# Layer 0 of a graph kernel: a fill on another queue, a new order of gathers and scatters, and eight merge buffers

## The chip, the cores and the metric

One core of a Trainium2 chip runs the whole program in one launch. The metric is the device time of an execution in microseconds (us). Engines are called TensorE (PE), VectorE (DVE), ScalarE (ACT), GpSimd (POOL) and SyncE (SP). SyncE and ScalarE can issue plain transfers, each on a queue of its own (q1 and q10 in the trace); GpSimd issues indirect ones (q0). All queues share 16 DMA engines.

## The reference

Four graph layers run one after the other on 100000 nodes of 32 features and 25000 edges, each on the normalized input, each added to it. The change touches only layer 0, an attention over edges grouped by their source node:

```
h = relu(layernorm(x))
msg[e]   = sum over 4 taps s of basis[e,s] * (h[dst[e]] @ weight[tap(e,s)])
alpha[e] = leaky_relu((h @ root)[src[e]] . a1 + msg[e] . a2)
ex[e]    = exp(alpha[e] - max of alpha over the edges of src[e])
out[n]   = sum of msg[e]*ex[e] over src[e]=n / (sum of ex[e] + 1e-16) + (h @ root)[n] + bias
x = x + out
```

Layers 1 to 3 are a segment maximum, a relational layer and a graph convolution with a gradient gate.

## The kernel before

Edges lie 128 x 196, and a group is 4 columns, 512 edges; there are 49 groups (NG). Layer 0 (`first_layer`) goes over them once.

Its start. SyncE loads edges, attributes and some 50 small pieces of weights (`load`, L410), many in rows of 128 bytes. VectorE clears a block of empty rows, and SyncE writes it 49 times over the table `softmax` in memory (L440, 53312 KB): four slots for each node, each a running sum of 32 values, a denominator and a maximum. Behind that SyncE stores transposed keys (L444); from these it spreads the key rows of each group to all partitions (`spread_keys`, L226), which VectorE compares with each edge's own key (L764).

The loop. Per group, GpSimd gathers x of both ends of each edge: 8 indirect DMAs (`gather_x`), for the first 16 groups (LEAD0) ahead of the loop. VectorE, TensorE and ScalarE normalize, multiply by the taps (`weigh`), score, and sum the edges of one node within a column into `part`. A column's sums are then merged with the table: GpSimd gathers the old state (`gather_state`, L493, one DMA a column), VectorE and ScalarE rescale and add (`merge`, `merge_end`, the last step L716), GpSimd scatters the new state (`scatter_state`, L498). The columns go in two pairs with a buffer each, and a node may come again in the next group, so a pair's gather waits until its scatter has landed.

The order. Each engine runs its instructions in the order written. VectorE's `body(g)` has the first half of the group's taps, the merge of pair 0 of group g - LAG0, the second half, and the merge of pair 1 of group g - LAG0; LAG0 is 2 and `part` has two buffers. After the last group LAG0 bodies have only merges. GpSimd's turn for a group is: gather pair 0, two x gathers, gather pair 1, two x gathers, scatter pair 0, two x gathers, scatter pair 1, two x gathers; the x gathers are those of group g + 16, so the last 16 turns have none. GpSimd's first state gather waits for the fill (`s_zero`).

Of the kernel before, what the change touches and what calls it, by code (L numbers as in the profile page):

```python
# [41 lines left out]
LN_EPS = EPS * F * F * F  # L42
LN_GAIN = float(F) ** 0.5

LAG0 = 2
LEAD0 = 16

PER_R1 = 5
# [35 lines left out]
def along(ap, n):  # L84
    return ap.unsqueeze(1).to_broadcast([ap.shape[0], n, ap.shape[1]])
# [204 lines left out]
def first_layer(nc, t, M):  # L290

    with ExitStack() as ctx:
# [50 lines left out]
        masked = sb("masked", [P, G, P])  # L343
        less = sb("less", [P, G])
        V = sb("V", [P, G, F + 1])
        part = [sb(f"part{u}", [P, G, W]) for u in range(2)]
        old = [sb(f"old{q}", [P, 2, W]) for q in range(2)]
        new = [sb(f"new{q}", [P, 2, W]) for q in range(2)]
        gaps = sb("gaps", [P, 2, 2])
# [36 lines left out]
        @block.sync  # L386
        def _(sp):
            def load_edges(to, flat, signal):
                for lo, hi in ((0, 112), (112, P - 1)):
                    sp.dma_start(to[lo:hi], flat[T * lo:T * hi].rearrange("(p t) -> p t", t=T)).then_inc(signal, 16)  # L390
                sp.dma_start(to[P - 1:P, 0:LAST], flat[T * (P - 1):E].rearrange("(p t) -> p t", p=1)).then_inc(signal, 16)

            sp.wait_ge(s_fill, 1)
            for k in ("src", "dst"):
                load_edges(M.node[k], t[k], s_node)
            for k, name in (("src", "src"), ("dst", "dst"), ("type", "edge_type_86")):
                load_edges(keyI[k], t[name], s_idx)
            pairs = t["edge_attr_2"]
            for lo, hi in ((0, 112), (112, P - 1)):
                sp.dma_start(attr[lo:hi, :, :], pairs[T * lo:T * hi, :].rearrange("(p t) d -> p t d", t=T)).then_inc(s_attr, 16)  # L400
            sp.dma_start(attr[P - 1:P, 0:LAST, :], pairs[T * (P - 1):E, :].rearrange("(p t) d -> p t d", p=1)).then_inc(s_attr, 16)

            sp.wait_ge(s_wz, 1)
            w0 = t["L0_gnn_weight"].rearrange("k f o -> f k o")
            root = t["L0_gnn_root_weight"]
            w1 = t["L1_gnn_W1"]
            row = lambda a: a.rearrange("(a f) -> a f", a=1).to_broadcast([P, F])

            def load(dst, src):
                sp.dma_start(dst, src).then_inc(s_w, 16)  # L410
                n_weights[0] += 1

            for i in range(G):
                b = slice(F * i, F * i + F)
                load(taps0[b, :, :], w0)
                load(rootw[b, :], root)
                load(M.ROOT[b, b], root)
                load(M.SLB[b, b], t["L2_gnn_self_loop_weight"])
                load(M.W3B[b, b], t["L3_gnn_W"])
                j, c = i // 2, slice(HID * (i % 2), HID * (i % 2) + HID)  # L420
                load(M.W1S[b, j, c], w1[0:F, :])
                load(M.W1D[b, j, c], w1[F:2 * F, :])
                load(M.W1E[b, j, c], w1[2 * F:3 * F, :])
                for n, a in enumerate((t["L2_gnn_A1_w"], t["L2_gnn_A2_w"])):
                    load(a12[:, n, i, :], a)
            for i in range(2):
                b = slice(HID * i, HID * i + HID)
                load(M.b1col[b, :], t["L1_gnn_b1"].rearrange("(f a) -> f a", a=1))
                load(M.W2B[b, F * i:F * i + F], t["L1_gnn_W2"])
                load(att[:, i, :], row(t["L0_gnn_att_weight"][F * i:F * i + F]))  # L430
            load(M.bias0[:, :], row(t["L0_gnn_bias"]))
            load(M.b2row[:, :], row(t["L1_gnn_b2"]))
            load(M.a1row[:, :], row(t["L2_gnn_A1_b"]))
            load(M.a2row[:, :], row(t["L2_gnn_A2_b"]))
            load(M.b3row[:, :], row(t["L3_gnn_b"]))
            load(M.WCR[0:REL, 0:NB], t["L2_gnn_w_comp"])
            load(M.WCR[0:REL, NB:NB + F], t["L2_gnn_rel_emb"])

            sp.wait_ge(s_empty, 1)
            sp.dma_start(M.softmax.rearrange("(p a r) w -> p a (r w)", p=P, a=NT // P // CR),  # L440
                         along(empty_rows[:, :, :, :].rearrange("p r k w -> p (r k w)"), NT // P // CR)).then_inc(s_zero, 16)
            sp.wait_ge(s_kc, 2)
            for n, k in enumerate(("src", "dst", "type")):
                sp.dma_start(M.keyT[k].rearrange("(h a) p -> a h p", h=2), kT[:, n, :, :]).then_inc(s_kt, 16)  # L444
            sp.wait_ge(s_kt, 48)

            def keys_and_clears(g, u, i):
                sp.wait_ge(keys_free, g + 1)
                sp.nop(nofuse=True)
                spread_keys(sp, M, "src", keys, u, g, keys_in)  # L450
                clear_rows(sp, M, (M.maxes,), g, cleared)

            each_group(keys_and_clears)
            sp.wait_ge(cleared, 16 * NG)

        @block.gpsimd
        def _(pool):
# [29 lines left out]
            def start_x(g):  # L487
                wait(pool, x_in[g % 2], 16 * 2 * G * (g // 2))
                pool.nop(nofuse=True)
# [6 lines left out]
            def scatter_state(g, pair):  # L496
                for j in pair:
                    nc.gpsimd.indirect_dma_start(out=slots(M.softmax, SLOTS), out_offset=rows_at(M.softmax_at, G * g + j),  # L498
                                                 in_=new[j // 2][:, j % 2, :], in_offset=None).then_inc(state_out[j], 16)

            pool.wait_ge(s_node, 16 * 2 * PARTS)
            for g in range(LEAD0):
                start_x(g)
                gather_x(g, range(2 * G))
            pool.wait_ge(s_at, 1)
            pool.wait_ge(s_zero, 16)
            for g in range(NG):
                more = g + LEAD0 < NG
                ahead = lambda a, b: gather_x(g + LEAD0, range(a, b)) if more else None
                if more:  # L510
                    start_x(g + LEAD0)
                for n in range(2):
                    wait(pool, state_out[2 * n], 16 * g)
                    wait(pool, state_out[2 * n + 1], 16 * g)
                    pool.nop(nofuse=True)
                    gather_state(g, (2 * n, 2 * n + 1))
                    ahead(2 * n, 2 * n + 2)
                for n in range(2):
                    pool.wait_ge(merged, 2 * g + n + 1)
                    pool.nop(nofuse=True)  # L520
                    scatter_state(g, (2 * n, 2 * n + 1))
                    ahead(4 + 2 * n, 6 + 2 * n)
            for j in range(G):
                pool.wait_ge(state_out[j], 16 * NG)

# [1 line left out]
        def _(act):  # L527
# [4 lines left out]
            def body(g, u, i):  # L532
# [8 lines left out]
                    norm.take_root(act, g + 1)  # L541
                if live(g - 1):
                    act.wait_ge(sums_ready, g)
                    nc.scalar.activation(part[1 - u][:, :, 0:F + 1], psV[:, :, :], ACT.Copy).then_inc(part_ready, 1)
                if live(g + 1):
                    norm.relu(act, g + 1)
                    act.wait_ge(hT_psum, g + 2)
# [3 lines left out]
                if live(g):  # L551
# [2 lines left out]
                        last = nc.scalar.activation(diag[:, j, :], M.ident[:, :], ACT.Copy, scale=alpha[:, j:j + 1])  # L554
                    last.then_inc(diag_ready, 1)

            norm.square(act, 0)
            norm.take_root(act, 0)
            norm.relu(act, 0)
# [62 lines left out]
        def _(dve):  # L622
# [72 lines left out]

            s = Steps(dve, s_dve)

            def merge(pair, g, v):
                mine = part[v][:, 2 * pair:2 * pair + 2, :]
                o, n = old[pair], new[pair]  # L700
                for j in (2 * pair, 2 * pair + 1):
                    dve.wait_ge(state_in[j], 16 * g + 16)
                dve.wait_ge(part_ready, g + 1)
                s.done(nc.vector.tensor_tensor(n[:, :, MAX], o[:, :, MAX], mine[:, :, MAX], ALU.max))
                s.sync()
                s.done(nc.vector.tensor_tensor(gaps[:, 0, :], o[:, :, MAX], n[:, :, MAX], ALU.subtract))
                nc.vector.tensor_tensor(gaps[:, 1, :], mine[:, :, MAX], n[:, :, MAX], ALU.subtract).then_inc(gaps_ready, 1)

            def merge_end(pair, g, v):
                mine = part[v][:, 2 * pair:2 * pair + 2, :]  # L710
                o, n = old[pair], new[pair]
                dve.wait_ge(fade_ready, 2 * g + pair + 1)
                s.done(nc.vector.tensor_tensor(kept[:, :, :], o[:, :, 0:F + 1], rep(fade[:, 0, :], F + 1), ALU.mult))
# [20 lines left out]
            def body(g, u, i):  # L734
# [5 lines left out]
                if live(g - 1):  # L740
                    dve.wait_ge(spread_ready, g)
                    s.done(nc.vector.tensor_tensor(masked[:, :, :], off[:, :, :], psA[:, :, :], ALU.add))
                    s.sync()
                    s.done(nc.vector.reduce_max(part[1 - u][:, :, MAX], masked[:, :, :], AX.X))
                    s.sync()
                    nc.vector.tensor_tensor(less[:, :], alpha[:, :], part[1 - u][:, :, MAX], ALU.subtract).then_inc(less_ready, 1)
                if live(g):
                    weigh(g, u, 1)
                if live(g - 1):
                    dve.wait_ge(ex_ready, g)  # L750
                    nc.vector.tensor_tensor(V[:, :, 0:F], msg[1 - u][:, :, 0:F], rep(V[:, :, F], F), ALU.mult).then_inc(V_ready, 1)
                if live(g - LAG0):
                    merge(0, g - LAG0, u)
                if live(g + 1):
                    norm.sum_squares(dve, g + 1)
                if live(g - LAG0):
                    merge_end(0, g - LAG0, u)
                if live(g + 1):
                    norm.scale(dve, s, g + 1)
                if live(g):  # L760
# [14 lines left out]
                                                   ALU.mult, ALU.max).then_inc(alpha_ready, 1)  # L775
                    dve.wait_ge(keys_free, g + 3)
                if live(g - LAG0):
                    merge(1, g - LAG0, u)
                    merge_end(1, g - LAG0, u)

            nc.vector.sem_inc(keys_free, 2)
            dve.wait_ge(x_in[0], 16 * 2 * G)
# [1338 lines left out]
```

## Time and profile before

| | us |
|---|---|
| median of 3 runs | 5039.71 (5032.54 to 5040.48) |
| profiled execution | 5033.25 |
| its span, first to last instruction | 5031.1 |
| layer 0, to its last scatter's issue | 1145.41 |
| first gather of layer 1 | 1150.58 |

| engine | busy over the span | share |
|---|---|---|
| GpSimd | 3704.8 | 74% |
| VectorE | 3158.5 | 63% |
| TensorE | 1897.7 | 38% |
| ScalarE | 1211.5 | 24% |

The shares are means over layers with different limits; the rows below are from layer 0, but for one group from layer 3, where two queues meet. A timeline row has the start and duration of an instruction, its engine, line and operation, and in brackets how long the engine stood idle before it and what ended that. SPq and ACTq are the issues of transfers.

### The profile page before, as it was taken

What the parts mean: (1) busy time and instruction counts of PE and PEld (TensorE: products, weight loads), DVE (VectorE), ACT (ScalarE), POOL (GpSimd) and SP (SyncE); (2) the same over time, 40 slices, a digit from 0 to 9 for tenths busy, and PEclk for the clock granted to TensorE, in tenths of its full rate; (3) what the DMA queues carried; (4) which work ended last, traced back from release to release, by engine and by line L of the source; (5) the groups of instructions that cost most, each with busy time, mean ns of one, the idle gap of its engine ahead of it and who ended that gap; (6) DMA issues with size and microseconds to landing.
All of it is one profiled execution on the core that took longest, in us unless ns stands there. A gap on an engine that the chain in (4) does not pass through costs nothing. (4 is left out here: it accounts for less than half of the span.)

```text
span 5031.1 us, 31801 instructions
## 1 busy us (share of the span) xinstructions
PE 1897.7 (38%) x6434; PEld 1290.7 (26%) x6434; DVE 3158.5 (63%) x8218; ACT 1211.5 (24%) x2584; POOL 3704.8 (74%) x3172
## 2 busy tenths in 40 slices
PE   1366555661222222226666664333333222222220
PEld 0133322331111111113333332332232122222210
DVE  3477777884555555547666665776775566666665
ACT  0123222331222222212222222222221222222212
POOL 7577777446777777767777776777777788888864
PEclk7677788885555555556666666555555555555555
DMA  7622222223333333323333333455554444444448
GB/s 302 233 78 78 78 81 85 84 62 98 100 99 97 95 98 99 100 62 66 63 64 64 63 64 58 119 131 134 115 117 91 101 114 101 107 110 98 98 89 322
DMA packets 395774, 530.10 MB, mean 105 GB/s; under 512 B 248521, under 2 KB 281210, under 8 KB 380858
## 3 DMA queue, kind: packets, MB, share of 16 engines
q1 hardware_dynamic: 108458, 283.02, 16.3%
q0 software_dynamic: 166208, 97.04, 15.1%
q10 hardware_dynamic: 120912, 148.02, 9.2%
q14 instruction: 145, 1.19, 0.1%
q8 instruction: 51, 0.84, 0.1%
HBM read 337.20 MB, written 190.62 MB: 105 GB/s over the span
## 5 line engine op out<-in xcount | busy, mean ns | idle before, releaser
L1243 POOL DMA_INDIRECT sums<-e_part,sum_at x392 | 675.2, 1722 | 202.4 <-issue 110.4
L1218 PE MATMUL e_psV<-e_V,e_same 128*128 128x33 f32 x1176 | 288.2, 358 | 715.0 <-ACT e_part L1938 454.3
L1218 PEld LDWEIGHTS e_psV<-e_V,e_same 128*128 128x128 f32 x1176 | 262.3, 287 | 776.1 <-issue 750.7
L1243 POOL DMA_INDIRECT square_sums<-e_part,square_at x196 | 384.5, 1962 | 80.7 <-issue 57.3
L1377 PE MATMUL e_psB<-e_WB,e_hT 128*128 128x512 f32 x392 | 325.9, 928 | 303.9 <-DVE e_prod L1441 303.9
L585 PE MATMUL e_psX<-e_WB,e_hT 128*128 128x425 f32 x392 | 250.8, 731 | 257.0 <-DVE e_prod L724 233.8
L498 POOL DMA_INDIRECT softmax<-e_new,softmax_at x196 | 193.5, 987 | 183.0 <-DVE e_new L716 132.0
L286 PE MATMUL e_psT<-ident,e_h 128*128 128x128 f32 x294 | 106.6, 430 | 575.2 <-ACT e_h L1926 208.9
L286 PE MATMUL e_psT<-ident,H 128*128 128x128 f32 x98 | 33.7, 448 | 751.3 <-ACT H L279 751.3
L257 ACT ACTIVATE e_sq<-e_diff 128x256 f32<-128x256 f32 x147 | 61.2, 416 | 925.3 <-DVE e_diff L252 925.3
L888 POOL DMA_INDIRECT maxes<-e_new,max_at x196 | 224.4, 1145 | 75.9 <-issue 60.1
L1760 POOL DMA_INDIRECT e_R<-sums,src_half x196 | 226.2, 1154 | 71.9 <-issue 43.6
L983 DVE TENSOR_TENSOR e_new<-e_old,kept 128x66 f32<-128x66 f32 x98 | 22.8, 233 | 387.4 <-DMA e_old<-maxes,max_at 387.4
L1909 POOL DMA_INDIRECT e_CS<-sums,src_half x196 | 199.6, 1019 | 68.9 <-issue 48.8
L1336 POOL DMA_INDIRECT e_MX<-maxes,node_src x196 | 194.8, 994 | 71.9 <-issue 48.5
L484 POOL DMA_INDIRECT X<-in_x_dram,node_src x196 | 192.4, 981 | 67.9 <-issue 65.5
L883 POOL DMA_INDIRECT e_old<-maxes,max_at x196 | 191.4, 977 | 69.1 <-issue 58.5
L1911 POOL DMA_INDIRECT e_RD<-sums,node_dst x196 | 198.1, 1011 | 59.7 <-issue 53.6
L484 POOL DMA_INDIRECT X<-in_x_dram,node_dst x196 | 196.4, 1002 | 59.8 <-issue 57.6
L877 POOL DMA_INDIRECT e_ST<-softmax,node_src x196 | 190.9, 974 | 66.3 <-issue 59.1
L877 POOL DMA_INDIRECT e_ST<-softmax,node_dst x196 | 191.9, 979 | 59.7 <-issue 59.4
L1336 POOL DMA_INDIRECT e_MX<-maxes,node_dst x196 | 191.3, 976 | 59.7 <-issue 57.3
(306 smaller groups left out, 7267.3 us busy)
## 6 DMA issues: line engine op xcount, KB each, us to landing
H<-softmax ACTq DMA_DIRECT2D x33, 1632.0 KB, 7.3
softmax<-H SPq DMA_DIRECT2D x1, 53312.0 KB, 145.1
e_nA<-maxes ACTq DMA_DIRECT2D x33, 1584.0 KB, 8.0
maxes<-zeros SPq DMA_DIRECT2D x49, 1056.0 KB, 6.1
sums<-zeros SPq DMA_DIRECT2D x49, 528.0 KB, 5.1
e_keys<-keyT_src SPq DMA_DIRECT2D x98, 256.0 KB, 3.7
e_keys<-keyT_dst SPq DMA_DIRECT2D x98, 256.0 KB, 3.3
d_S<-square_sums SPq DMA_DIRECT2D x17, 792.0 KB, 8.4
```

What stands on the lines that cost most here:

```text
L484: nc.gpsimd.indirect_dma_start(out=M.X[:, side, c, :], out_offset=None, in_=t["x"], in_offset=rows_at(M.node[("src", "dst")[side]], c)).th ...
L498: nc.gpsimd.indirect_dma_start(out=slots(M.softmax, SLOTS), out_offset=rows_at(M.softmax_at, G * g + j), in_=new[j // 2][:, j % 2, :], in_ ...
L585: nc.tensor.matmul(psX[j % 2][0][:, 0:cut], hT[:, 1, :], w[:, 0:cut], start=True, stop=True)
L877: nc.gpsimd.indirect_dma_start(out=ST[u][:, j, :, :].rearrange("p k w -> p (k w)"), out_offset=None, in_=M.softmax, in_offset=rows_at(M.no ...
L888: nc.gpsimd.indirect_dma_start(out=slots(M.maxes, SLOTS), out_offset=rows_at(M.max_at, G * g + j), in_=new[j // 2][:, j % 2, :], in_offset ...
L1218: last = nc.tensor.matmul(psV[:, j, :], same[:, j, :], V[:, j, 0:width], start=True, stop=not first)
L1243: nc.gpsimd.indirect_dma_start(out=sums, out_offset=rows_at(at, G * g + j), in_=part[g % 2][:, j, :], in_offset=None, compute_op=ALU.add). ...
L1336: return nc.gpsimd.indirect_dma_start(out=MX[u][:, j, :, :].rearrange("p k w -> p (k w)"), out_offset=None, in_=M.maxes, in_offset=rows_at ...
L1377: nc.tensor.matmul(psB[j % 2][:, :, :].rearrange("p f b -> p (f b)"), hT[:, 0, :], WB2[:, j, :, :].rearrange("p f b -> p (f b)"), start=Tr ...
L1760: return nc.gpsimd.indirect_dma_start(out=R[u][:, j, :], out_offset=None, in_=slots(M.sums, 2), in_offset=rows_at(M.src_half[0], G * g + j))
L1909: return nc.gpsimd.indirect_dma_start(out=CS[u][:, j, :], out_offset=None, in_=slots(M.sums, 2), in_offset=rows_at(M.src_half[1], G * g + j))
L1911: return nc.gpsimd.indirect_dma_start(out=RD[u][:, j - G, :, :].rearrange("p k w -> p (k w)"), out_offset=None, in_=M.sums, in_offset=rows ...
```

## The change

LAG0 is 8, and `part` has eight buffers. The fill of `softmax` goes out on ScalarE's queue as soon as the empty rows are ready. GpSimd gathers the state of group 0 before the loop; in the loop each pair's scatter is followed by x gathers, and then by the same pair's gather for the next group, which waits for that scatter. The x gathers of groups 16 to 48 are spread evenly over four places in each of the first 39 turns.

```diff
-LAG0 = 2
+LAG0 = 8
...
-        part = [sb(f"part{u}", [P, G, W]) for u in range(2)]
+        part = [sb(f"part{u}", [P, G, W]) for u in range(LAG0)]
...
-            sp.wait_ge(s_empty, 1)
-            sp.dma_start(M.softmax.rearrange("(p a r) w -> p a (r w)", p=P, a=NT // P // CR),
-                         along(empty_rows[:, :, :, :].rearrange("p r k w -> p (r k w)"), NT // P // CR)).then_inc(s_zero, 16)
             sp.wait_ge(s_kc, 2)
...
+            later = [(g, j) for g in range(LEAD0, NG) for j in range(2 * G)]
+            spread = NG - LAG0 - 2
+            place = [0]
+
+            def ahead(g, k):
+
+                until = min(len(later), len(later) * (4 * g + k + 1) // (4 * spread))
+                for h, j in later[place[0]:until]:
+                    if j == 0:
+                        start_x(h)
+                    gather_x(h, (j,))
+                place[0] = until
...
             pool.wait_ge(s_zero, 16)
+            for n in range(2):
+                gather_state(0, (2 * n, 2 * n + 1))
             for g in range(NG):
-                more = g + LEAD0 < NG
-                ahead = lambda a, b: gather_x(g + LEAD0, range(a, b)) if more else None
-                if more:
-                    start_x(g + LEAD0)
-                for n in range(2):
-                    wait(pool, state_out[2 * n], 16 * g)
-                    wait(pool, state_out[2 * n + 1], 16 * g)
-                    pool.nop(nofuse=True)
-                    gather_state(g, (2 * n, 2 * n + 1))
-                    ahead(2 * n, 2 * n + 2)
                 for n in range(2):
                     pool.wait_ge(merged, 2 * g + n + 1)
                     pool.nop(nofuse=True)
                     scatter_state(g, (2 * n, 2 * n + 1))
-                    ahead(4 + 2 * n, 6 + 2 * n)
+                    ahead(g, 2 * n)
+                    ahead(g, 2 * n + 1)
+                    if live(g + 1):
+                        pool.wait_ge(state_out[2 * n], 16 * g + 16)
+                        pool.wait_ge(state_out[2 * n + 1], 16 * g + 16)
+                        pool.nop(nofuse=True)
+                        gather_state(g + 1, (2 * n, 2 * n + 1))
...
+            act.wait_ge(s_empty, 1)
+            act.dma_start(M.softmax.rearrange("(p a r) w -> p a (r w)", p=P, a=NT // P // CR),
+                          along(empty_rows[:, :, :, :].rearrange("p r k w -> p (r k w)"), NT // P // CR)).then_inc(s_zero, 16)
             norm.square(act, 0)
```

The other edits replace `part[1 - u]` and `part[v]` by `part[g % LAG0]` of the group in question.

## Rows read from the trace of the kernel before

**Rows 1.** Timeline of GpSimd over layer 0: start, duration, engine, line, operation.
```profile
188.15 0.95 POOL L493 DMA_INDIRECT e_old<-softmax,softmax_at  x1 [0.30 <-issue]
...
211.58 1.00 POOL L498 DMA_INDIRECT softmax<-e_new,softmax_at  x1 [19.96 <-DVE e_new L716]
...
256.00 0.99 POOL L498 DMA_INDIRECT softmax<-e_new,softmax_at  x1 [0.30 <-issue]
...
872.32 0.99 POOL L498 DMA_INDIRECT softmax<-e_new,softmax_at  x1 [0.30 <-issue]
...
1053.94 0.97 POOL L498 DMA_INDIRECT softmax<-e_new,softmax_at  x1 [6.92 <-DVE e_new L716]
...
1062.46 0.99 POOL L498 DMA_INDIRECT softmax<-e_new,softmax_at  x1 [1.20 <-DVE e_new L716]
...
1071.30 0.97 POOL L498 DMA_INDIRECT softmax<-e_new,softmax_at  x1 [6.56 <-DVE e_new L716]
...
1141.55 0.99 POOL L498 DMA_INDIRECT softmax<-e_new,softmax_at  x1 [1.20 <-DVE e_new L716]
...
1145.41 0.96 POOL L498 DMA_INDIRECT softmax<-e_new,softmax_at  x1 [0.30 <-issue]
```

**Rows 2.** Timeline of VectorE over the start of layer 0.
```profile
3.34 0.11 DVE L626 MEMSET H<- 128x64 f32 x1
...
39.02 0.99 DVE L664 TENSOR_TENSOR H<-H,e_att 128x800 f32<-128x800 f32 x1 [12.95 <-DMA WCR<-in_L_gnn_rel_emb_dram]
...
65.24 1.01 DVE L732 TENSOR_REDUCE e_msg<-e_prod 128x33 f32<-128x825 f32 x1
...
184.50 0.69 DVE L764 TENSOR_TENSOR e_same<-e_keys,key_src 128x512 f32<-128x512 f32 x1 [118.24 <-DMA e_keys<-keyT_src]
...
198.97 0.68 DVE L764 TENSOR_TENSOR e_same<-e_keys,key_src 128x512 f32<-128x512 f32 x1
```

**Rows 3.** Timeline of SyncE at 34.
```profile
34.79 0.60 SPq L440 DMA_DIRECT2D softmax<-H  x1
35.44 117.58 SPq L444 DMA_DIRECT2D keyT_src<-H  x1
```

**Rows 4.** Windows: busy time and instructions of each engine, PE clock, DMA share, GB/s.
```profile
300.00:800.00 500.00, 297.65 (x825) 161.09 (x825) 365.27 (x928) 146.92 (x343) 381.23 (x390) 0.78 0.28 81
900.00:1100.00 200.00, 135.82 (x395) 74.51 (x396) 170.94 (x437) 70.02 (x162) 91.21 (x94) 0.83 0.26 83
```

**Rows 5.** DMA queues in layer 3, 3143-3145, then 3148.5-3149: packets, MB, share.
```profile
q10 hardware_dynamic: 42, 0.52, 68.1%
q1 hardware_dynamic: 45, 0.09, 19.8%
q0 software_dynamic: 39, 0.02, 7.6%
...
q1 hardware_dynamic: 81, 0.15, 82.4%
q10 hardware_dynamic: 79, 0.01, 14.9%
q0 software_dynamic: 18, 0.01, 7.7%
```

**Rows 6.** DMA queues in layer 0, 6 to 37, then 60 to 150.
```profile
q1 hardware_dynamic: 6736, 1.15, 20.5%
...
q1 hardware_dynamic: 4084, 35.55, 97.0%
q0 software_dynamic: 2278, 1.17, 4.3%
```

**Rows 7.** The page's DMA issues: size, and us from issue to landing.
```profile
softmax<-H SPq DMA_DIRECT2D x1, 53312.0 KB, 145.1
```

**Rows 8.** Landing times of the scatters (L498), then of the gathers (L493).
```profile
DMA to landing us min/median/max: 2.1/2.7/5.1
...
DMA to landing us min/median/max: 2.3/2.4/6.0
```

More of the change, by code:

```diff
@@ L543, in body @@
                     act.wait_ge(sums_ready, g)
-                    nc.scalar.activation(part[1 - u][:, :, 0:F + 1], psV[:, :, :], ACT.Copy).then_inc(part_ready, 1)
+                    nc.scalar.activation(part[(g - 1) % LAG0][:, :, 0:F + 1], psV[:, :, :], ACT.Copy).then_inc(part_ready, 1)
                 if live(g + 1):
@@ L696, in _, with merge @@
             s = Steps(dve, s_dve)
-            def merge(pair, g, v):
-                mine = part[v][:, 2 * pair:2 * pair + 2, :]
+            def merge(pair, g):
+                mine = part[g % LAG0][:, 2 * pair:2 * pair + 2, :]
                 o, n = old[pair], new[pair]
@@ L707, in merge, with merge_end @@
                 nc.vector.tensor_tensor(gaps[:, 1, :], mine[:, :, MAX], n[:, :, MAX], ALU.subtract).then_inc(gaps_ready, 1)
-            def merge_end(pair, g, v):
-                mine = part[v][:, 2 * pair:2 * pair + 2, :]
+            def merge_end(pair, g):
+                mine = part[g % LAG0][:, 2 * pair:2 * pair + 2, :]
                 o, n = old[pair], new[pair]
@@ L743, in body @@
                     s.sync()
-                    s.done(nc.vector.reduce_max(part[1 - u][:, :, MAX], masked[:, :, :], AX.X))
+                    s.done(nc.vector.reduce_max(part[(g - 1) % LAG0][:, :, MAX], masked[:, :, :], AX.X))
                     s.sync()
-                    nc.vector.tensor_tensor(less[:, :], alpha[:, :], part[1 - u][:, :, MAX], ALU.subtract).then_inc(less_ready, 1)
+                    nc.vector.tensor_tensor(less[:, :], alpha[:, :], part[(g - 1) % LAG0][:, :, MAX], ALU.subtract).then_inc(less_ready, 1)
                 if live(g):
@@ L752, in body @@
                 if live(g - LAG0):
-                    merge(0, g - LAG0, u)
+                    merge(0, g - LAG0)
                 if live(g + 1):
@@ L756, in body @@
                 if live(g - LAG0):
-                    merge_end(0, g - LAG0, u)
+                    merge_end(0, g - LAG0)
                 if live(g + 1):
@@ L777, in body @@
                 if live(g - LAG0):
-                    merge(1, g - LAG0, u)
-                    merge_end(1, g - LAG0, u)
+                    merge(1, g - LAG0)
+                    merge_end(1, g - LAG0)
             nc.vector.sem_inc(keys_free, 2)
```

## The prediction, made before the change was run

> **What bounds the kernel now.** I read the table of windows first, then the timelines of GpSimd, VectorE and SyncE over layer 0, then the DMA views. Layer 0 ends with the scatter issued at 1145.41 [rows 1]; nothing after it changes, so a change of that moment is the change of the time.
>
> Layer 0 has three parts. The start: VectorE reaches its first comparison of keys at 66.25 (65.24 + 1.01) and then stands 118.24 us, until 184.50, for key rows that it needs from memory [rows 2]. Their store was issued right behind the 53 MB fill on the same queue, and SyncE was held 117.58 us in that issue [rows 3]. GpSimd meanwhile issues its 128 advance x gathers and the four state gathers of group 0 (the last at 188.15) and issues its first scatter at 211.58 [rows 1]. The middle: from 300 to 800 GpSimd issues 390 indirect DMAs in 500 us, one per 1.28 us; it shows as 76% busy (381.23), since each has 0.3 us of issue gap, but it is full [rows 4]. With 16 DMAs a group this is 20.54 us a group (256.00 to 872.32 is 30 groups [rows 1]). The end of it: once the x gathers are used up, GpSimd waits 6.9 and 6.6 us a group for VectorE, and the period is VectorE's own: 17.36 us (1053.94 to 1071.30 [rows 1]), at 85% busy (170.94 of 200 [rows 4]).
>
> So the change matters in three places: when VectorE starts, how many DMAs a group costs GpSimd, and how merges drain at the end.
>
> **Part 1, the fill on ScalarE's queue.** The empty rows are ready at 3.45 (3.34 + 0.11 [rows 2]), so the fill is issued at about 3.6 instead of 34.79. It no longer stands ahead of the key store. But it now runs beside everything that SyncE loads at the start. How do the DMA engines divide themselves? Before, fill and loads never overlapped, so I take a place where a long transfer of ScalarE's queue (q10) ran beside SyncE's (q1) and GpSimd's (q0): from 3143 to 3145 they moved 42, 45 and 39 packets, although those of q10 were 12 KB and those of q1 2 KB. From 3148.5 to 3149 q10's are small ones, 0.01 MB in 79, and again it is 79 to 81 with q1 [rows 5]. One packet each in turn, whatever its size. The loads from 6 to 37 are 6736 packets [rows 6]; the fill is 53312 KB in pieces of 8.7 KB (35.55 MB in 4084 packets [rows 6]), 6272 packets. One for one, the loads take as long as the whole fill. The fill took 145.1 us from issue to landing [rows 7]; the loads' own time is 20.5% of 31 us, 6.4 us [rows 6]. Both end at about 3.6 + 145.1 + 6.4 = 155. The weights, which VectorE had at 39.02 [rows 2], come 116 us later.
>
> From the weights to the first comparison took 66.25 - 39.02 = 27.2 us [rows 2]: new start 182.3, against 184.50. The key store follows the loads on SyncE's queue. It was let go at 35.44 + 117.58 = 153.02 and the keys came at 184.50, 31.5 us [rows 2, 3], with the fill's end still in the way; so at worst 155 + 31.5 = 186.5. I take 182.3: the stall is exchanged for one of the same length on the weights. Bounds: 66.25, if the loads were not slowed at all; and 207, if they got through only behind the fill (148.7) and then took their own 31 us [rows 6] and the 27.2.
>
> The Trainium skill, "DMA: Bandwidth & Descriptors" (Queues, rings and completion order), says that a DMA engine takes queues in turn by whole packets, and that a packet has typically 9 to 17 descriptors. If a turn of the loads took that many and a turn of the fill one, the loads would be through early, and rival A below is what follows; no such turn is in [rows 5].
>
> ScalarE itself waits for nothing new: its first instruction that needs data comes after VectorE's, and it has no other DMA in layer 0. GpSimd's x gathers were moved beside the fill before too (2278 packets of q0 from 60 to 150 [rows 6]), and they now have slack in any case.
>
> **Part 2, eight groups of lag.** Merges of group 0 now stand in body 8 of VectorE, not body 2. A body without merges takes 14.47 us (184.50 to 198.97 [rows 2]); from the comparison of body 1 to the first scatter, through a body with the first merge, it was 211.58 - 198.97 = 12.6. First scatter after the change: start + 7 x 14.47 + 12.6 = start + 113.9, so 296.2, where it was 211.58. That is 84.6 us lost at the start: GpSimd has issued its 132 DMAs by 189.4 and then waits 107 us at the first merge, with the x gathers that it could issue queued behind the wait. Eight buffers instead of two add no instruction: 0.
>
> **Part 3, spread x gathers and the new order.** 264 x gathers are left for 39 groups: 6.77 a group, and 8 of state, 14.77 DMAs. At 20.54 / 16 = 1.284 us each this is 18.96 us a group, over VectorE's 17.36, so GpSimd stays the bound: 39 x 18.96 = 739.5 us. The new wait, for the pair's own scatter before its next gather, has three or four x gathers ahead of it: 1.3 + 3 x 1.28 = 5.1 us after the second scatter's issue, and a scatter lands 2.7 us after its issue, at most 5.1 [rows 8]. Cost 0; without that cover 1.4 us a pair (2.7 - 1.3), 3.8 at the longest landing. Behind the wait stands only the other pair's scatter, whose merge comes 8.5 us after the first (1053.94 to 1062.46 [rows 1]) and whose turn comes at 9.5. So nothing is late there.
>
> **Part 4, the drain.** After group 39's first scatter, at 296.2 + 739.5 = 1035.7, VectorE is in body 47. It has two bodies left, 2 x 17.36 = 34.7; it was let run ahead within a group, for which I take off 5. Then groups 41 to 48 have only merges. Now the wait for the scatter is bare. One pair: 1.3 + 2.7 + 0.3 until its gathers, 2.5 for these, 6.8; a group 13.6, and 14.9 with a landing of 3.4. I take 14.2: 7 x 14.2 = 99.4, and 3.9 from the last group's first scatter to its last, as from 1141.55 to 1145.41 [rows 1]. The last scatter: 1035.7 + 34.7 - 5 + 99.4 + 3.9 = 1168.7.
>
> **Sum.** 1168.7 - 1145.4 = +23 us. In parts: start -2, later merges +87, the middle and the drain -62 (after the first scatter 872.5 us instead of 933.8). The profiled execution took 5033.25 (span 5031.1), so 5056; it is 6.5 under the median of the runs, 5039.71, which gives 5063. I predict 5058.
>
> **Rival A, the loads are not starved** (14%; the opposite sign). Small load packets pass several at a time, the weights land about when they did, and VectorE starts at 66.25. Its first merge could be at 180; GpSimd's last state gather, 188.15, lands 2.4 us later [rows 8], and with the merge the first scatter is at 193. Then 193 + 739.5 + 34.7 - 5 + 99.4 + 3.9 = 1065.5, 80 us early: 4953 by the profile, 4960 by the median. For it: the loads are short, and 118 us of VectorE's idle is the largest gap of the layer. Against it: [rows 5]. It decides at a start of 182 - 23 = 159, weights at 132.
>
> **Rival B, a share in between** (12%): the loads get two or three turns to one of the fill. Weights at 86 or 60, start 113 or 87, 46 or 72 us gained: 4961 to 5013, with 4990 in the middle.
>
> **Rival C, the starved loads cost more** (10%): the loads follow the fill, start at 207, +25 on the sum, or the drain runs at VectorE's 17.36 a group, +22: 5078 to 5100.
>
> **That it does not do what it says** stands in the forecast: the fill is issued early, but not the keys or weights.
>
> **The numbers.** Forecast 64%; its own range is 5033 to 5083: the start between 172 and 190, 1.257 to 1.284 us a DMA (16 us over the 39 groups), 14.47 within 0.5 a body, the drain within 7 us. The whole range, 4965 to 5085, takes in B and leaves out A and most of C. About 0.2%, 10 us, is what a measurement can tell from no change. Of the forecast's 64, 48 are slower by more, 13 within, 3 faster; C is slower; A is faster; B faster but for 1. Faster 0.28, same 0.14, slower 0.58.
>
> **What would show it.** VectorE's first use of the weights (L664 before) near 155 and its first key comparison near 182; rival A has them near 40 and 66. The first scatter near 296 after some 107 us of wait on GpSimd; 193 in rival A. From 350 to 1000 some 78 DMAs per 100 us, at 19 us a group. Bare waits for scatters only in the last eight groups, at 14 us a group. If the middle runs at VectorE's 17.4 instead, the spread was worth 60 us more than I gave it and the forecast fails by that step; if the weights land before 130, it fails by the first.

## The result and the profile after

The changed kernel takes 5088.17 us (median of 4 runs, 5081.68 to 5091.57); beside it the kernel before took 5040.09. The ratio is 1.0097, 95% interval 1.008 to 1.0115: slower by some 48 us, where +18 was forecast with an upper bound of 5085. The direction was right and the size was not. The profiled execution took 5081.68 us, 48.4 more than that of before.

The end of layer 0 shows where the time is. Timeline of GpSimd, after (columns as in [rows 1]):

```profile
184.86 0.95 POOL L490 DMA_INDIRECT e_old<-softmax,softmax_at  x1 [0.30 <-issue]
289.56 1.00 POOL L495 DMA_INDIRECT softmax<-e_new,softmax_at  x1 [103.75 <-DVE e_new L727]
...
1059.26 0.99 POOL L495 DMA_INDIRECT softmax<-e_new,softmax_at  x1 [5.59 <-DVE e_new L727]
...
1189.45 0.97 POOL L495 DMA_INDIRECT softmax<-e_new,softmax_at  x1 [0.30 <-issue]
1200.52 0.99 POOL L888 DMA_INDIRECT e_ST<-softmax,node_src  x1 [10.10 <-POOLq L292]
```

These are group 0's last state gather and first scatter, the first scatter of group 39, the last scatter, and layer 1's first gather. The last scatter went from 1145.41 [rows 1] to 1189.45, +44.0; layer 1's first gather from 1150.58 to 1200.52, +49.9; the span grew by 48.6. So layer 0 is nearly all of it, and 5.9 us of it lie between its last scatter and the next layer.

VectorE at the start, after:

```profile
152.11 0.99 DVE L675 TENSOR_TENSOR H<-H,e_att 128x800 f32<-128x800 f32 x1 [109.29 <-DMA WCR<-in_L_gnn_rel_emb_dram]
...
179.28 0.68 DVE L775 TENSOR_TENSOR e_same<-e_keys,key_src 128x512 f32<-128x512 f32 x1
...
193.24 0.68 DVE L775 TENSOR_TENSOR e_same<-e_keys,key_src 128x512 f32<-128x512 f32 x1
```

The weights are used at 152.11, where it was 39.02, and the comparison of keys waits for nothing more but starts at 179.28, where it was 184.50 [rows 2]. DMA queues from 120 to 130, and the fill in the list of issues (size, us to landing), after:

```profile
q10 hardware_dynamic: 447, 3.89, 94.5%
q0 software_dynamic: 256, 0.13, 4.4%
q1 hardware_dynamic: 445, 0.05, 3.6%
...
softmax<-H ACTq DMA_DIRECT2D x1, 53312.0 KB, 146.4
```

447 packets of the fill beside 445 of the loads: as many of the one as of the other, though 447 carry 3.89 MB and 445 only 0.05. Whether a turn is one packet of each or several of each, the counts don't tell. So the loads, which were through 37 us after the start before [rows 6], last about as long as the fill, as [rows 5] had it.

In the middle the new wait shows. GpSimd from the first scatter of group 3, SyncE at that moment, the landing time of the scatter issued at 347.45 alone, and those of all scatters, after:

```profile
346.15 0.99 POOL L495 DMA_INDIRECT softmax<-e_new,softmax_at  x1 [0.30 <-issue]
347.45 0.98 POOL L495 DMA_INDIRECT softmax<-e_new,softmax_at  x1 [0.30 <-issue]
...
351.31 0.95 POOL L481 DMA_INDIRECT X<-in_x_dram,node_dst  x1 [0.30 <-issue]
353.46 0.95 POOL L490 DMA_INDIRECT e_old<-softmax,softmax_at  x1 [1.20 <-issue]
...
346.65 0.53 SPq L221 DMA_DIRECT2D maxes<-zeros  x1
...
DMA to landing us min/median/max: 5.3/5.3/5.3
...
DMA to landing us min/median/max: 2.1/2.2/6.0
```

The gather that waits for the pair's own scatter stands at 353.46 after 1.20 us of idle, 6.0 us behind the issue at 347.45; three x gathers stood between. SyncE had just issued its clear of 1056 KB of `maxes`. The profile names "issue" as the releaser; what it was is tested below. The next scatters are 1.20 - 0.30 = 0.90 us later than need be. Between the first scatters of groups 0 and 39 there are 16 idle times of over 0.4 us ahead of a state gather. Fourteen are this wait, and all of them are a first pair's: 12 of the 24 first pairs with three x gathers behind them wait, 2 of the 15 with four, and none of the 39 second pairs, though 24 of these have three. The other two (1.44 and 1.79 us) stand between the two gathers of a pair, where no scatter is waited for; what they are was not found.

The same scatter in the kernel before, the second of group 3's first pair, with SyncE's clear and its landing time:

```profile
278.13 0.98 POOL L498 DMA_INDIRECT softmax<-e_new,softmax_at  x1 [0.30 <-issue]
...
278.58 0.71 SPq L221 DMA_DIRECT2D maxes<-zeros  x1
...
DMA to landing us min/median/max: 3.9/3.9/3.9
```

There the clear is issued 0.45 us behind the scatter, here 0.80 us ahead of it. From group 3 to 38 the landings after go by that place: 4.9 to 5.7 us with the clear 0.5 to 1.3 us ahead, 6.0 with it at the same moment, 4.1 to 4.3 with it 2 us ahead, 3.9 to 4.1 with it 0.4 behind, and 2.2 with it 1.7 us or more behind. The second scatter of a second pair, with no clear within 3.7 us, lands in 2.2 to 2.7.

VectorE near the end of the x gathers, and GpSimd's windows as in [rows 4], after:

```profile
1004.89 0.42 DVE L250 TENSOR_REDUCE e_total<-X 128x8 f32<-128x256 f32 x1 [8.35 <-DMA X<-in_x_dram,node_dst]
...
1028.10 0.42 DVE L250 TENSOR_REDUCE e_total<-X 128x8 f32<-128x256 f32 x1 [6.30 <-DMA X<-in_x_dram,node_dst]
...
1052.52 0.42 DVE L250 TENSOR_REDUCE e_total<-X 128x8 f32<-128x256 f32 x1 [7.49 <-DMA X<-in_x_dram,node_dst]
...
300.00:800.00 500.00, 323.17 (x884) 169.16 (x883) 388.89 (x991) 157.68 (x365) 376.34 (x381) 0.79 0.28 84
900.00:1100.00 200.00, 113.18 (x300) 62.77 (x299) 131.76 (x349) 50.86 (x123) 132.58 (x135) 0.70 0.21 59
```

From 300 to 800 GpSimd issues 381 DMAs, 76 per 100 us, where 78 were forecast. In the last three turns with x gathers VectorE waits 6 to 8 us for x, then GpSimd waits 3.03, 4.39 and 5.59 us for the merges.

### The profile page after: what moved, and what is told of

Same layout as the page of the kernel before. It is cut to its first block and busy times, and to the rows that moved or that the text cites. A ratio compares the mean times of both kernels' runs of the same rounds, so it can differ in the third digit from the quotient of the medians.

```text
span 5079.7 us, 31801 instructions
## 1 busy us (share of the span) xinstructions
PE 1898.8 (37%) x6434; PEld 1283.2 (25%) x6434; DVE 3156.8 (62%) x8218; ACT 1212.5 (24%) x2584; POOL 3714.3 (73%) x3172
## 3 DMA queue, kind: packets, MB, share of 16 engines
q1 hardware_dynamic: 102170, 228.43, 13.6%
## 5 line engine op out<-in xcount | busy, mean ns | idle before, releaser
L490 POOL DMA_INDIRECT e_old<-softmax,softmax_at x196 | 192.4, 982 | 104.9 <-issue 70.3
## 6 DMA issues: line engine op xcount, KB each, us to landing
softmax<-H ACTq DMA_DIRECT2D x1, 53312.0 KB, 146.4
```

## The experiments

Theory after the first result: the start, the lag and the drain cost what the prediction said; the excess is in the middle, in bare landings of scatters and in x gathers that come just in time. The first four runs take the change apart.

**fill_only**: the kernel before, with only the fill moved to ScalarE's queue.

> The kernel before with the fill alone moved to ScalarE's queue. Theory (the fill starves the weight loads, so the stall is exchanged for one as long): weights on VectorE near 152, first key comparison near 179 instead of 184.5, all else as before: 5035, 5 us under the kernel before. Rival (the early fill by itself makes the layer slower, by delaying the x gathers or the indices too): first scatter later than 211.6, 5050 or more.

Measured 5029.17, ratio 0.9988 (0.9978 to 0.9997). The weights are used at 152.37 and the first comparison at 179.37, as in the changed kernel. Moving the fill exchanges one stall for another and gives 5 us, as expected.

**lag_only**: the kernel before, with only the lag and its buffers (the diff leaves out the places that use a buffer).

```diff
-LAG0 = 2
+LAG0 = 8
...
-        part = [sb(f"part{u}", [P, G, W]) for u in range(2)]
+        part = [sb(f"part{u}", [P, G, W]) for u in range(LAG0)]
```

> The kernel before with a lag of eight groups and eight buffers alone; fill, order and x gathers as before. Theory (eight groups of lag are what costs, since VectorE starts no earlier): first scatter at 184.5 + 114 = 298 instead of 211.6; then 33 turns of 20.4 us, 8 of 17.4 and 7 of 11.1, the last scatter at 1190 and not 1145: 5085. Rival (the new order and the spread gathers are what costs): the lag is absorbed, within 10 us of 5040.

Measured 5082.01, ratio 1.0095 (1.0078 to 1.0112). The first scatter, the last, and layer 1's first gather:

```profile
295.59 1.00 POOL L498 DMA_INDIRECT softmax<-e_new,softmax_at  x1 [102.92 <-DVE e_new L716]
...
1189.85 0.97 POOL L498 DMA_INDIRECT softmax<-e_new,softmax_at  x1 [0.31 <-issue]
1195.04 0.99 POOL L877 DMA_INDIRECT e_ST<-softmax,node_src  x1 [4.22 <-POOLq L292]
```

So the lag alone costs as much as the whole change, and at this lag the fill with the new GpSimd program gives next to nothing back. Its turns of 16 DMAs take 20.4 us in the mean with no bare wait, and layer 1 begins after 4.22 us.

**lag2**: the changed kernel with `LAG0 = 2`; the spread then covers 45 turns.

> The changed kernel with a lag of two groups (the x gathers are then spread over 45 turns). Theory: first scatter at 179 + 27 = 206; 45 turns of 13.87 indirect transfers at 1.317 us, 18.3 us each, 822; two of 17.4, two of 14: last scatter near 1080, 65 us before the kernel before's: 4975. Rival (the wait for the pair's own scatter and the spread gathers cost more than they save): 5040 or more.

Measured 5009.51, ratio 0.9946 (0.993 to 0.9963). The gain is there, but the time is 35 us over the expectation: the 43 turns before the last two with x take 19.0 us in the mean, not 18.3, with bare landings in many, and those two 21.7 and 23.2. The middle is the part that the prediction doesn't price.

**hold_fill**: the fill waits for weights and key stores.

```diff
             act.wait_ge(s_empty, 1)
+            act.wait_ge(s_w, 16 * n_weights[0])
+            act.wait_ge(s_kt, 48)
             act.dma_start(M.softmax.rearrange(...
```

> The changed kernel with the fill held until weights and stored keys have landed. Theory: weights near 39, first key comparison near 66 to 70; the fill lands near 41 + 145 and some 25 more for the clears and key rows beside it, 210 to 215; first scatter near 218 instead of 289.6, and from there 900 us as in the changed kernel: last scatter near 1118, 70 us before the changed kernel's: 5015. Rival (GpSimd's queue is full anyhow, VectorE's start is off the path): 5080 to 5090.

Measured 5016.21, ratio 0.9958 (0.9942 to 0.9975). Weights at 37.29, first comparison at 64.58, first scatter at 220.81. The 39 turns after it take 770.0 us, as in the changed kernel (769.7): the middle's excess has nothing to do with the start. It is also rival A's start, and not rival A's time: the fill now lands at 215, and the first state gather waits for it:

```profile
214.97 0.95 POOL L490 DMA_INDIRECT e_old<-softmax,softmax_at  x1 [30.23 <-DMA softmax<-H]
```

**order_back**: the changed kernel, with the order of the kernel before in GpSimd's loop (the edit is told in words here).

```diff
-                for n in range(2):
-                    (scatter pair n; x; x; wait for it; gather pair n)
+                for n in range(2):
+                    (scatter pair n; x)
+                for n in range(2):
+                    (wait for pair n's scatter; gather pair n; x)
```

> The changed kernel with one part undone: all four scatters of a group go out ahead of the next group's four gathers again, as in the kernel before; the spread of the x gathers, the lag of eight and ScalarE's fill stay. Theory (the pair's wait for its own scatter is what the new order costs): the 14 waits of 0.7 to 1.8 us ahead of a state gather between the first scatters of groups 0 and 36 go, and with them about 13 us of the 700; the drain runs at some 11.1 us a group instead of 13.6, 8 x 2.5 = 20 us less; the 10.1 us between layers become 4.2, 6 less; the x waits of turns 36 to 38 stay. Sum -39: about 5049, ratio to the kernel before 1.001 to 1.004. Rival (the order costs nothing in the middle, because GpSimd then waits for VectorE's merge instead, the gathers being later against the merge): turns stay near 19.5, and only the drain and the boundary give back 26: 5062.

Measured 5100.36, ratio 1.0133 (1.0116 to 1.015): slower than the changed kernel, so the theory fell. What the rival said of the middle is there, but not its time. No landing is bare any more, but GpSimd now waits for VectorE's merge in nearly every turn:

```profile
318.26 0.99 POOL L495 DMA_INDIRECT softmax<-e_new,softmax_at  x1 [1.19 <-DVE e_new L728]
...
338.24 0.99 POOL L495 DMA_INDIRECT softmax<-e_new,softmax_at  x1 [1.19 <-DVE e_new L728]
...
1088.21 0.99 POOL L495 DMA_INDIRECT softmax<-e_new,softmax_at  x1 [8.22 <-DVE e_new L728]
...
1213.88 0.99 POOL L889 DMA_INDIRECT e_ST<-softmax,node_src  x1 [9.93 <-POOLq L292]
```

The first 35 turns take 691.3 us, 10 more than in the changed kernel (681.1); the four turns up to group 39, with late x, take 107.4 and not 88.6; the drain is 11.1 us a group, not 13.6. The new order is the better one while there are x gathers, the old one in the drain. The 9.93 us ahead of layer 1 stay, so they don't come from the order.

**lead24**: `LEAD0 = 24`.

> The changed kernel with the first 24 groups' x gathers issued ahead, not 16; 200 instead of 264 are left for the spread. Theory (the middle goes by GpSimd's count of DMAs): the 64 more lie in GpSimd's 104 us of idle at the start (82 us at 1.28), so the first scatter stays at 289.6; a turn has 13.1 DMAs, 16.7 us at 1.275, less than VectorE's 17.35, so the turns take 17.4 and up to 18 where a late landing is bare (only two or three x gathers cover it now). First scatter of group 39 at 970 to 992 instead of 1059, time 5000 to 5022, ratio 0.993 to 0.997. Rival (the waits for the scatters and for x set the turn, not the count): turns stay at 19 or more and the time above 5060.

Measured 5002.63, ratio 0.9939 (0.9922 to 0.9955), inside the theory's range. Start of group 0 and group 39:

```profile
289.65 1.00 POOL L495 DMA_INDIRECT softmax<-e_new,softmax_at  x1 [22.53 <-DVE e_new L727]
...
974.15 0.99 POOL L495 DMA_INDIRECT softmax<-e_new,softmax_at  x1 [5.70 <-DVE e_new L727]
```

The 64 gathers fit into the idle time (it falls from 103.75 to 22.53 us), and 85 us are gained in the middle: GpSimd's count is what the middle mostly goes by, though 20.5 us of waits for scatters and merges are left in it. Most turns of 13 DMAs took 16.6 to 16.9 us, so the 17.36 that I took from [rows 1] as VectorE's own period is not its limit.

**best1**: a first attempt at all in one: the fill held, `LEAD0 = 20`, `spread = NG - LAG0 - 5`, and the order of order_back.

> Three findings in one kernel: the fill waits until weights and keys are there (as in the run that held the fill), GpSimd has the old order of scatters and gathers, 20 groups of x gathers go ahead and the rest ends three groups earlier, so that VectorE never waits for x. Theory: first scatter 220 as with the fill held; 36 turns of 14.44 DMAs at 1.275 = 18.4 us, so the 36th at 884; three at VectorE's 17.35, 936; from there to the last scatter 116 us as in the run with only the lag (1074.0 to 1190), 1052, against 1145 in the kernel before: -93, about 4941, ratio 0.98. Rival (with the old order and few x gathers between, GpSimd waits for VectorE's merges, or the landing of the gathers holds VectorE): turns at 19.5, +40: 4980.

Measured 5003.66, ratio 0.9939 (0.9922 to 0.9956): 63 us short, as the rival has it and more. The 36 turns took 19.75 us, with 1.2 to 2.4 us of wait for merges in most. The first scatter came at 231.9 and not 220, since 160 x gathers stood ahead of it. The first turns of order_back are as long (19.75 us): the old order brings its waits for merges along.

**clears_early**: two clears in each of the first 25 bodies, none later.

```diff
-                clear_rows(sp, M, (M.maxes,), g, cleared)
+                for h in (2 * g, 2 * g + 1):
+                    if h < NG:
+                        clear_rows(sp, M, (M.maxes,), h, cleared)
```

> The changed kernel, but SyncE issues two of the 1056 KB clears of the maxes table in each of the first 25 bodies of VectorE and none in the last 24. Theory (a scatter lands late, 5 to 6 us, when a clear moves beside it, and is bare where only three x gathers are ahead of the wait): from about the first scatter of group 18 on (VectorE's body 25) no state gather waits more than 0.6 us until the drain, and turns of 14 and 15 DMAs take 17.9 and 19.1 to 19.5; before that the waits are longer than now, 2 us and more. Rival (the landings are late for a reason of the scatters' own, or of the ring): waits of 0.8 to 1.8 us every four or so turns in both halves, as now.

One execution, 5097.67, so the reading goes by its trace and not by its time. GpSimd, then SyncE, in the first half, and SyncE's last clear:

```profile
430.22 0.99 POOL L497 DMA_INDIRECT softmax<-e_new,softmax_at  x1 [0.30 <-issue]
...
438.00 0.95 POOL L492 DMA_INDIRECT e_old<-softmax,softmax_at  x1 [2.91 <-issue]
...
429.42 1.18 SPq L221 DMA_DIRECT2D maxes<-zeros  x2
...
579.22 0.51 SPq L221 DMA_DIRECT2D maxes<-zeros  x1
```

Ten of the first fourteen turns have a bare wait of 1.68 to 3.01 us. From the turn that begins at 578.72 until the drain there is none, in 25 turns: they end with the last clear. That is the theory, a few turns earlier than I put it, since SyncE runs ahead of VectorE. SyncE also issues a read of key rows just ahead of each clear; these reads go on behind 579.22, once a body, and without the clears there is no wait. A clear beside a scatter makes its landing late.

**cover4**: as many x gathers, but four or five behind the first pair.

```diff
-                until = min(len(later), len(later) * (4 * g + k + 1) // (4 * spread))
+                until = min(len(later), len(later) * (10 * g + k) // (10 * spread))
...
-                    ahead(g, 2 * n)
-                    ahead(g, 2 * n + 1)
+                    ahead(g, (6, 10)[n])
```

> The changed kernel with a group's x gathers divided otherwise between its two pairs: four or five behind the first pair's scatters, two or three behind the second's, as many in all. Theory (the 16 bare landings of the middle, 13 us, are first-pair scatters beside which SyncE's clear of the maxes moves, and which three x gathers don't cover): they go, the first scatter of group 39 comes at about 1046 instead of 1059, and the time falls by 13 to about 5075, ratio 1.006 to 1.008. Rival (the late landings come with either pair): as many waits behind the second pair, which has less cover now, and longer: 5090 or more.

Measured 5069.9, ratio 1.0071 (1.0057 to 1.0085), span 12.0 less than after. The idle time ahead of state gathers falls from 13.0 to 2.5 us over the 39 turns, and of the 2.5 all but 0.1 stand between the two gathers of a pair. The landings themselves are as late as in the changed kernel, 5.2 to 5.5 us in most turns, so it is the cover that does it. Group 39 comes at 1051.05, 8.2 earlier (some issues are a little longer). No wait moved to the second pair: the late landings are the first pair's, beside which the clear is issued.

**spread36**: `spread = NG - LAG0 - 5`.

> The changed kernel with its x gathers spread over 36 turns instead of 39. Theory (GpSimd's DMAs are the bound, so the 12.1 us that it waits in turns 36 to 38 for VectorE, which waits for x, are only exchanged): a turn has 15.3 DMAs, 19.7 us and a landing now and then, so the first scatter of group 36 comes at 1005 to 1013 instead of 990; then three turns without x at 14 to 17 us, and group 39 at 1052 to 1060 as now: time within 8 us of 5088. Rival (the x gathers that come just in time are a cost of their own): the 12.1 us are gained, group 39 at 1047 or less, 5076.

Measured 5071.91, ratio 1.0075 (1.0061 to 1.0088). By time the rival is nearer, by group 39 (1051.37) neither: ahead of state gathers only 2.8 us of idle time are left up to group 36's first scatter, where it was 13.0, which I hadn't counted and which is more than the 7.9 by which group 39 is early. Between the first scatters of groups 36 and 39 three turns without x take 46.4 us; in the changed kernel the three with late x took 69.5, but issue 21 x gathers more, 27 us at 1.287. So the 12.1 us of waits for x look exchanged, not gained; the run does not isolate it.

**best2**: all in one.

```diff
-LAG0 = 8
-LEAD0 = 16
+LAG0 = 5
+LEAD0 = 19
...
-            spread = NG - LAG0 - 2
+            spread = NG - LAG0 - 4
...
+            (the fill held, and the x gathers divided, as in the runs above)
+            (from group NG - LAG0 - 1 on: both scatters, then both gathers)
```

> All findings in one: the fill held back behind weights and keys; 19 groups of x gathers ahead, which fill the 30 us that GpSimd waited for the fill; five groups of lag, so that the x gathers can be spread over 40 turns; four or five x gathers behind the first pair; the change's order while there are x gathers, the old one in the last six groups. Theory: first scatter at 221; 40 turns of 14 DMAs at 1.287 and few bare waits, 18.1 us, 945; four groups without x at 15, 1005; five at 11.1 and the last group's own 4, 1064; 6 more between the layers than before. Against 1145 and 4.2 us before: -75, 4960, ratio 0.985. Rival (VectorE's chain of body and merges can't follow at 18.1 with only five groups of lag, or x comes too late): 19.5 a turn, 5015, no better than the fill held alone.

Measured 4978.93, ratio 0.9891 (0.9875 to 0.9906): between theory and rival. With just six x gathers a turn the division came out at three and three, and 34 first-pair waits were bare, 32.2 us together.

**best3**: the same with four and two.

```diff
-                    ahead(g, (6, 10)[n])
+                    ahead(g, (7, 10)[n])
```

> The kernel with all findings in one, and one number changed: of the six x gathers of a turn, four stand behind the first pair's scatters and two behind the second's; there were three and three, and the first pair's wait was bare for 0.9 to 2.1 us in 35 of its 40 turns. Theory (a clear moves beside the first pair's scatters in every turn, and three x gathers don't cover its landing): those waits go, 40 turns of 14 DMAs at 1.288 take 721 us instead of 760, the first scatter of group 40 comes at 940 instead of 978, and the time falls by some 35 to 4943, ratio 0.982. Rival (two x gathers don't cover the second pair's landing either, or VectorE is next at 18): as many waits behind the second pair or at the merges, 4965 to 4985.

Measured 4954.03, ratio 0.9839 (0.9826 to 0.9853), the fastest of all. Group 40's first scatter, best2 and then best3:

```profile
978.43 1.00 POOL L495 DMA_INDIRECT softmax<-e_new,softmax_at  x1 [0.30 <-issue]
```

```profile
948.90 0.99 POOL L495 DMA_INDIRECT softmax<-e_new,softmax_at  x1 [0.30 <-issue]
```

One x gather moved per turn is worth 30 us there, 25 in the time; the bare waits fall from 32.2 us to none. Expected were 38 and 35: issues of 1.30 us, not 1.288, took the rest there. It is not the cover alone. The second scatter of group 10's first pair, best2 and then best3:

```profile
DMA to landing us min/median/max: 5.3/5.3/5.3
```

```profile
DMA to landing us min/median/max: 3.9/3.9/3.9
```

In best3 the clear is issued some 0.45 us behind that scatter in most turns, and not 0.8 ahead, and the landing is earlier too. The two are not separated here; cover4 shows the cover by itself.

## Why the prediction was wrong in size

**Part 1 held.** Weights at 152.11 (155 forecast), first comparison at 179.28 (182.3). Equal counts of packets was the right reading of [rows 5]; rivals A and B fell with it, and C with the first comparison and with the drain at 13.6 us a group. The Trainium skill, "DMA: Bandwidth & Descriptors" (Queues, rings and completion order), has engines take queues in turn by packets of typically 9 to 17 descriptors; a turn of so many loads against one piece of the fill would have let them through early, and 447 beside 445 don't show it.

**Part 2 held.** First scatter at 289.56 (296.2). A body takes 193.24 - 179.28 = 13.96 us, not 14.47; the wait was 103.75 (107). lag_only bears out the price of the lag by itself.

**Part 3 failed**, at "Cost 0". From the first scatter of group 0 to that of group 39 it took 769.7 us, not 739.5. The rate was right: 576 DMAs, mean 0.987 us and 0.30 between, 741.4. What I had not priced was 10.4 us of bare landings and 12.1 us of waits for merges that wait for x; 2.6 us more are the two idle times between gathers, and 3.2 us remain, spread over the small gaps. The cover of 5.1 us was right for three x gathers, but it was just the longest landing of [rows 8], with nothing to spare. Two things were missing. From a landing to the gather that waited for it pass some 0.7 us (347.45 + 5.3 = 352.75, and the gather at 353.46), so three x gathers cover a landing of 4.4 us and no more. And the landing was too short: the median of 2.7 mixes first and second pairs, and in the kernel before the first pair's already took 3.5 to 4.2 us beside SyncE's clear in most turns with x gathers, hidden behind six other DMAs. I did not ask what moves beside the scatter that the new wait waits for: the clear now goes out at most 1.3 us ahead of it in most turns, and the landing is then 4.9 to 6.0. clears_early shows the cause, cover4 the price. For x I counted GpSimd's DMAs and not when VectorE needs each: the spread ends in the turn in which the last are used. By spread36 an earlier end would hardly have saved these 12.1 us, though that run does not isolate them.

**Part 4 held.** From group 39's first scatter to the last it took 130.2 us (133.0 forecast), at 13.6 us a group (14.2).

**"Nothing after it changes" failed** by 5.9 us, the longer gap ahead of layer 1.

In sum, against the forecast: start -6.6, middle +30.2, drain -2.8, gap +5.9, the later layers -1.3: +25 on the profiled execution, where 5056 was forecast and 5081.68 measured.

## What to carry to other kernels

A wait that is moved must be priced with what moves beside it in its new place, not with the median landing of its old one; and what covers it needs room to spare. Where one engine issues everything, count its DMAs first, and put as many as possible into its idle time: eight more groups of x gathers ahead were worth 85 us here. A large fill on another queue does not free small loads beside it: here they got one packet for each large one of the fill, and were through at 152 us and not 39. Let it wait until they are through.

## What the runs showed of the hardware

Beside the equal counts of packets: the fill takes 146.4 us beside the loads, and 175.8 us when held until after them, beside key reads, clears and x gathers. The gap between the last scatter and layer 1's first gather is 4.2 us in the three kernels whose x gathers go in blocks of two (before, fill_only, lag_only) and 9.4 to 10.8 in all others, whatever their lag, order or fill; nothing but the landing of the last scatter shows in it. What lengthens it was not found. Nor was it found why an x gather's issue takes 0.95 to 1.00 us as a rule, up to 1.18 in some turns, and 1.46 or 1.47 five times in the changed kernel.
